# Channels by component in a graph network kernel: a half-width node product and a padded radial input

## The diff under test

The 192 vector channels are laid out by component (component outermost) in every table, on the host; the output is put back in the old order there. In this layout a slice of 128 columns of the sums holds two channel groups, and each slice of `wbig` is a 128 by 128 block diagonal, so a node block's product is four matmuls of 128 columns in place of four of 256. The product over the component is written component outermost, and its reduction reads across it. The radial input has 16 rows for each edge of a tile in place of 10, the last 6 zero.

```diff
-        prod = sb("prod", [P, U, MUL, 3])
+        prod = sb("prod", [P, U, 3, MUL])
...
-        emb_sb = rows_flat[0:10 * PER, 0:2 * COLS_IN].rearrange("p (h e) -> p h e", h=2)
+        emb_sb = rows_flat[:, 0:2 * COLS_IN].rearrange("p (h e) -> p h e", h=2)
-        fc1_bd = prod_flat[0:10 * PER, 0:PER * HID]
+        fc1_bd = prod_flat[:, 0:PER * HID]
...
-                sp.dma_start(fc1_bd[10 * j:10 * j + 10, HID * j:HID * j + HID], fc1).then_inc(s_in["weights"], 16)
+                sp.dma_start(fc1_bd[16 * j:16 * j + 10, HID * j:HID * j + HID], fc1).then_inc(s_in["weights"], 16)
...
-                            nc.scalar.activation(msg[:, r % 2, u, MUL * m:MUL * m + MUL],
+                            nc.scalar.activation(msg[:, r % 2, u, MUL * (m + 1):MUL * (m + 2)],
...
-                for c in range(4):
-                    ins = pe.matmul(ps[2 + b % 2][:, 0:D], turned[b % 2][:, P * c:P * c + P], wbig[:, c, :],
-                                    start=c == 0, stop=c == 3)
+                for n, c in enumerate((0, 2, 1, 3)):
+                    to = ps[2 + b % 2][:, P * (n // 2):P * (n // 2) + P]
+                    ins = pe.matmul(to, turned[b % 2][:, P * c:P * c + P], wbig[:, c, 0:P],
+                                    start=n % 2 == 0, stop=n % 2 == 1)
...
-                    s1 = g[:, :, MUL:D].rearrange("p u (i m) -> p u i m", m=3)
+                    s1 = g[:, :, MUL:D].rearrange("p u (m i) -> p u m i", m=3)
...
                         own.step(V.tensor_tensor(prod[:, u:u + 1, :, :], s1[:, u:u + 1],
-                                                 srt[:, one, SW + 1:SW + 4].unsqueeze(2).to_broadcast([P, 1, MUL, 3]),
+                                                 srt[:, one, SW + 1:SW + 4].unsqueeze(3).to_broadcast([P, 1, 3, MUL]),
                                                  ALU.mult))
...
-                    V.tensor_reduce(msg[:, r % 2, :, 3 * MUL:D], prod[:, :, :, :], mybir.AxisListType.X, ALU.add
+                    V.tensor_reduce(msg[:, r % 2, :, 0:MUL], prod[:, :, :, :].rearrange("p u m i -> p u i m"), mybir.AxisListType.X, ALU.add
                                     ).then_inc(k0["hot"], 1)
...
-    emb = np.zeros((EP, 10), np.float32)
-    emb[:E] = np.asarray(edge_attr_10)
+    emb = np.zeros((EP, 16), np.float32)
+    emb[:E, 0:10] = np.asarray(edge_attr_10)
...
-    x_pad[:N] = np.asarray(x)
+    x_pad[:N] = np.asarray(x)[:, PERM]
```

More of the change, by code:

```diff
@@ L48 @@
 SILU_NORM = 1.679177
+PERM = list(range(MUL)) + [MUL + 3 * n + m for m in range(3) for n in range(MUL)]
 assert NB == BG * NG and T % UT == 0 and T0 % UT == 0 and STEPS % 8 == 0 and NB - 1 == 8 * SIGN_STEPS
@@ L146, in build @@
         hot_w_flat = onehot_w[:, :, :, :].rearrange("p a u f -> p (a u f)")
-        prod_flat = prod[:, :, :, :].rearrange("p u i m -> p (u i m)")
+        prod_flat = prod[:, :, :, :].rearrange("p u m i -> p (u m i)")
         srt_flat = srt[:, :, :].rearrange("p t f -> p (t f)")
@@ L309, in _ @@
             for c in range(4):
-                sp.dma_start(wbig[:, c, :], w_big[c * P:(c + 1) * P, :]).then_inc(s_in["rows"], 16)
+                sp.dma_start(wbig[:, c, 0:P], w_big[c * P:(c + 1) * P, :]).then_inc(s_in["rows"], 16)
             for c in range(2):
@@ L1123, in _ @@
             alpha = (2.0 * MUL) ** -0.5 / 4.0
-            own.step(V.tensor_scalar(wbig[:, 0:3, :], wbig[:, 0:3, :], alpha, None, ALU.mult))
-            own.step(V.tensor_scalar(wbig[0:64, 3, :], wbig[0:64, 3, :], alpha, None, ALU.mult))
-            own.ordered(V.tensor_scalar(wbig[64:128, 3, :], wbig[64:128, 3, :], alpha * 3.0 ** -0.5, None, ALU.mult))
+            for c in (0, 1, 3):
+                own.step(V.tensor_scalar(wbig[:, c, 0:P], wbig[:, c, 0:P], alpha, None, ALU.mult))
+            own.step(V.tensor_scalar(wbig[0:64, 2, 0:P], wbig[0:64, 2, 0:P], alpha * 3.0 ** -0.5, None, ALU.mult))
+            own.ordered(V.tensor_scalar(wbig[64:128, 2, 0:P], wbig[64:128, 2, 0:P], alpha, None, ALU.mult))
             dve.sem_inc(s_wconst, 1)
@@ L1187, in _ @@
                     last = srt[:, bass.ds(UT * i + U * r + U - 1, 1), SW + 1:SW + 4].rearrange("p a m -> p (a m)")
-                    V.tensor_tensor(msg[:, r % 2, U - 1, 0:3 * MUL].rearrange("p (m i) -> p m i", m=3),
+                    V.tensor_tensor(msg[:, r % 2, U - 1, MUL:D].rearrange("p (m i) -> p m i", m=3),
                                     rows_buf[:, U * r + U - 1, 0:MUL].unsqueeze(1).to_broadcast([P, 3, MUL]),
                                     last.unsqueeze(2).to_broadcast([P, 3, MUL]), ALU.mult)
-                    V.tensor_reduce(msg[:, r % 2, :, 3 * MUL:D], prod[:, :, :, :], mybir.AxisListType.X, ALU.add
+                    V.tensor_reduce(msg[:, r % 2, :, 0:MUL], prod[:, :, :, :].rearrange("p u m i -> p u i m"), mybir.AxisListType.X, ALU.add
                                     ).then_inc(k0["hot"], 1)
@@ L1545, in by_lane @@
         return whole.reshape(P, -1)
-    emb = np.zeros((EP, 10), np.float32)
-    emb[:E] = np.asarray(edge_attr_10)
-    emb = emb.reshape(P, STEPS, PER, 10).transpose(2, 3, 1, 0)
+    emb = np.zeros((EP, 16), np.float32)
+    emb[:E, 0:10] = np.asarray(edge_attr_10)
+    emb = emb.reshape(P, STEPS, PER, 16).transpose(2, 3, 1, 0)
     dst_t = by_lane(dst, N - 1)
@@ L1555 @@
     x_pad = np.zeros((NP, D), np.float32)
-    x_pad[:N] = np.asarray(x)
-    w_big = np.zeros((2 * D, D), np.float32)
-    w_big[0:MUL, 0:MUL] = L0_gnn_w_00_0
-    w_big[D + 3 * MUL:2 * D, 0:MUL] = L0_gnn_w_11_0
-    for m in range(3):
-        w_big[MUL + m:D:3, MUL + m:D:3] = L0_gnn_w_10_1
-        w_big[D + MUL * m:D + MUL * (m + 1), MUL + m:D:3] = L0_gnn_w_01_1
+    x_pad[:N] = np.asarray(x)[:, PERM]
+    w_big = np.zeros((4, P, P), np.float32)
+    w00, w11, w01, w10 = (np.asarray(w) for w in (L0_gnn_w_00_0, L0_gnn_w_11_0, L0_gnn_w_01_1, L0_gnn_w_10_1))
+    for c, (upper, lower) in enumerate(((w00, w10), (w10, w10), (w11, w01), (w01, w01))):
+        w_big[c, 0:MUL, 0:MUL], w_big[c, MUL:P, MUL:P] = upper, lower
+    both = PERM + [D + n for n in PERM]
     arrays = {
@@ L1566 @@
         "attr_t": by_lane(edge_attr_4), "iw_t": by_lane(edge_weight), "ow_t": by_lane(edge_weight_n2),
-        "emb": emb.reshape(PER * 10, STEPS * P),
-        "w_big": w_big,
+        "emb": emb.reshape(PER * 16, STEPS * P),
+        "w_big": w_big.reshape(4 * P, P),
         "fc1": L0_gnn_fc_w1, "fc2": L0_gnn_fc_w2,
-        "gamma": np.asarray(L1_gnn_gamma)[None], "beta": np.asarray(L1_gnn_beta)[None],
-        "w_in_t": np.asarray(L1_gnn_W_in).T, "b_in": np.asarray(L1_gnn_b_in)[:, None],
-        "w_out_t": np.asarray(L1_gnn_W_out).T, "b_out": np.asarray(L1_gnn_b_out)[:, None],
-        "w_x2i": L1_gnn_W_x2i, "b_x2i": np.asarray(L1_gnn_b_x2i)[None], "w_h2h": L1_gnn_W_h2h,
+        "gamma": np.asarray(L1_gnn_gamma)[PERM][None], "beta": np.asarray(L1_gnn_beta)[PERM][None],
+        "w_in_t": np.asarray(L1_gnn_W_in)[PERM].T, "b_in": np.asarray(L1_gnn_b_in)[:, None],
+        "w_out_t": np.asarray(L1_gnn_W_out)[PERM].T, "b_out": np.asarray(L1_gnn_b_out)[:, None],
+        "w_x2i": np.asarray(L1_gnn_W_x2i)[:, both], "b_x2i": np.asarray(L1_gnn_b_x2i)[both][None],
+        "w_h2h": np.asarray(L1_gnn_W_h2h)[PERM][:, both],
     }
@@ L1584 @@
     r = run_bass_kernel_spmd(nc, [ins], core_ids=[0])
-    return r.results[0]["out_0"]
+    x2 = np.empty((N, D), np.float32)
+    x2[:, PERM] = r.results[0]["out_0"]
+    return x2
```

## What the kernel has to compute

```python
src = node_in[edge_src]
s0, s1 = src[:, :64], src[:, 64:].reshape(-1, 64, 3)
out0 = alpha * (einsum('ei,io->eo', s0 * a0, w_00_0)
                + inv_sqrt3 * einsum('eim,em,io->eo', s1, a1, w_11_0))
out1 = alpha * (einsum('ei,io,em->eom', s0, w_01_1, a1)
                + einsum('eim,io->eom', s1 * a0[:, :, None], w_10_1))
h = silu(edge_len_emb @ fc_w1 / sqrt(10)) * SILU_NORM      # 10 inputs, 64 hidden
messages = concatenate([out0, out1]) * (h @ fc_w2 / sqrt(64))
x = layernorm(x + segment_sum(messages, edge_dst) / 4)
```

## Where the time went without the edit

| | |
|---|---|
| profiled execution, its own time | 4360.9 us (span of the core 4359.2 us) |
| busy over the span | PE 3263.3, PEld 2386.3, VectorE 2900.2, ScalarE 1777.7, GpSimd 2971.3 us |
| stretch 600 to 1400 us (loop of the first layer), 800 us | PE 580.03, VectorE 702.90, ScalarE 531.01, GpSimd 609.23 us, DMA share 0.40 |
| in it, VectorE waited for gathered rows at L1137 | 81.2 us in 123 waits |
| in it, idle time of GpSimd before L521 put down to issue | 185.8 us in 610 gaps |
| stretch 1550 to 1600 us (node stage), 50 us | PE 45.34, VectorE 24.85, ScalarE 12.17 us, DMA share 1.03, 324 GB/s |
| product of the node stage, L809 | from 1461.4 to 1601.4 us, two instructions to a matmul |
| VectorE waited for L809 at L1262 | 55.0 us in 43 waits |
| radial stage, waits of ScalarE for L739 | 72.9 us in 55 waits |

### Profiler output for the unedited kernel

One profiled execution on the slowest core, in us unless ns is written; L12 is line 12 of the kernel. 1 busy time (PEld: TensorE's weight loads), 2 busy tenths in 40 slices (PEclk: granted clock), 3 DMA queues, 4 the chain that ended last, 5 costly groups with the idle time before them and its releaser, 6 DMA issues.

```text
span 4359.2 us, 73316 instructions
## 1 busy us (share of the span) xinstructions
PE 3263.3 (75%) x12521; PEld 2386.3 (55%) x12522; DVE 2900.2 (67%) x7383; ACT 1777.7 (41%) x5411; POOL 2971.3 (68%) x3056
## 2 busy tenths in 40 slices
PE   8857777777776787566666666588888888888788
PEld 3345555555555675455554455377777776455432
DVE  7578888888887564555555555466666665454468
ACT  7266666666666223333333333322222222232233
POOL 6567777777777227777777777777777777666611
PEclk9989999999999899878878888799999999898789
DMA  2045554333336772222222222377878877555754
GB/s 87 24 112 110 110 110 106 103 103 103 102 103 92 175 231 103 102 103 102 103 102 103 102 103 103 114 235 243 248 242 243 248 243 209 152 156 156 123 158 153
DMA packets 385094, 612.64 MB, mean 141 GB/s; under 512 B 180498, under 2 KB 206844, under 8 KB 384796
## 3 DMA queue, kind: packets, MB, share of 16 engines
q0 software_dynamic: 133632, 366.51, 29.8%
q1 hardware_dynamic: 251420, 245.67, 18.7%
HBM read 419.54 MB, written 192.40 MB: 140 GB/s over the span
## 4 chain that ended last, share of the span: by engine, by line
PE 26%; issue 21%; POOL 17%; DMA 15%; DVE 12%; ACT 4%; DVEq 3%; ACTq 1%; POOLq 1%; SPq 0%
POOL rows_buf L521 13%; DMA edge_rows<-rows_buf,idx_out 8%; PE ps L909 5%; PE ps L938 4%; PE ps L849 4%; PE ps L919 4%; DMA msg<-edge_rows 3%; POOL msg L472 2%; DMA rows_buf<-x_rows,idx_stage 2%; PE ps L809 2%; DMA rows_buf<-in_x,idx_stage 2%; PE ps L834 2%; ACT rows_buf L645 2%; DVE msg L1298 1%; POOL edge_rows L555 1%
## 5 line engine op out<-in xcount | busy, mean ns | idle before, releaser
L521 POOL DMA_INDIRECT rows_buf<-x_rows,idx_stage x928 | 957.7, 1032 | 368.1 <-issue 219.7
L521 POOL DMA_INDIRECT rows_buf<-in_x,idx_stage x928 | 907.3, 978 | 324.1 <-issue 275.2
L555 POOL DMA_INDIRECT edge_rows<-rows_buf,idx_out x928 | 914.3, 985 | 301.8 <-issue 200.6
L784 PE MATMUL ps<-rows_buf,onehot_w 128*128 128x256 f32 x1856 | 584.0, 397 | 364.6 <-DVE acc L1150 249.1
L645 ACT ACTIVATE rows_buf<-ps,srt 128x257 f32<-128x257 f32 x928 | 399.1, 476 | 794.9 <-PE ps L849 534.0
L614 ACT ACTIVATE msg<-rows_buf,srt 128x64 f32<-128x64 f32 x2088 | 523.8, 334 | 411.3 <-DMA rows_buf<-in_x,idx_stage 408.1
L909 PE MATMUL ps<-rows_buf,onehot_w 128*128 128x257 f32 x1856 | 504.4, 419 | 218.1 <-ACT onehot_w L675 165.3
L784 PEld LDWEIGHTS ps<-rows_buf,onehot_w 128*128 128x128 f32 x1856 | 339.3, 193 | 494.4 <-DVE acc L1150 312.9
L675 ACT ACTIVATE onehot_w<-onehot,srt 128x128 f32<-128x128 f32 x928 | 296.5, 390 | 758.1 <-DVE onehot L1414 737.6
L849 PE MATMUL ps<-acc,onehot 128*128 x1856 | 576.9, 467 | 3.2 <-ACT rows_buf L645 3.1
L786 PE MATMUL ps<-msg,onehot 128*128 128x256 f32 x1856 | 559.1, 383 | 0.0
(11 more groups left out here) (244 smaller groups left out, 4345.0 us busy)
## 6 DMA issues: line engine op xcount, KB each, us to landing
msg<-edge_rows SPq DMA_DIRECT2D x232, 516.0 KB, 4.9
edge_rows<-prod SPq DMA_DIRECT2D x104, 258.0 KB, 8.1
gate_parts<-msg SPq DMA_DIRECT2D x49, 512.0 KB, 3.3
srt<-gate_parts SPq DMA_DIRECT2D x49, 512.0 KB, 3.3
rows_buf<-in_x,idx_stage POOLq DMA_INDIRECT x928
edge_rows<-rows_buf,idx_out POOLq DMA_INDIRECT x928, 2.5
rows_buf<-x_rows,idx_stage POOLq DMA_INDIRECT x928
srt<-rec_list SPq DMA_DIRECT2D x464, 8.0 KB
```

The source lines that it names most:

```text
L521: pool.indirect_dma_start(out=rows_buf[:, U * r + u, 0:width], out_offset=None, in_=table, in_offset=bass.IndirectOffsetOnAxis(ap=idx_stag ...
L555: pool.indirect_dma_start(out=rows_dram, out_offset=bass.IndirectOffsetOnAxis(ap=idx_out[:, r, u:u + 1], axis=0), in_=rows_buf[:, U * r + ...
L784: pe.matmul(bank[:, 0:D], onehot_w[:, r % 2, u, :], rows_buf[:, U * r + u, 0:D], start=u % 2 == 0, stop=False, skip_group_check=True)
```

## Forecast, written ahead of the run

The prediction took GpSimd's gathers to pace the first loop, with VectorE becoming its limit, and TensorE to pace the node stage. It summed 4361.5 + 27 - 29 to about 4360 us, range 4326 to 4400 us.

## Measured

The kernel took 4312.0 us (median of 4 runs, 4307.4 to 4323.8), beside 4363.6 us for the kernel before (4 runs, 4358.7 to 4368.5).

The account below looks back on a forecast made before the run.

Parts of the forecast that it names:

- a loss in the first loop: First layer's loop: VectorE becomes the limit at 5.26 us a group; 232 groups at 0.1 us more plus jitter, about +27 us.
- a gain in the node stage: Node stage: narrower product instructions save 28 to 42 us over 49 blocks, counted as about 29 us because of DMA.
- gave the radial stage nothing: Radial stage: more bytes and rows but the same columns streamed, so no change in time was counted.
- GpSimd's gathers set its pace and VectorE has slack: First layer's loop: a group takes 5.16 us, of which VectorE waits 0.54 us for gathered rows.
- the size of the reduction's slowdown: First layer's loop: reading with a stride of 64 elements adds 0.64 us to each group's reduction.
- TensorE's product sets the pace: Node stage: TensorE limits at 2.16 us a block, with 4 transposes and 8 product instructions of 256 columns.
- DMA limits the gain: Node stage: blocks of zeros nearly saturate DMA, so about 29 us was counted out of 28 to 42 us.
- the 1.15 forecast: Node stage: eight product instructions of 128 columns take about 1.15 us in place of 1.73, or less if weight loads allow.
- The path to a slower kernel: First loop: the added 0.64 us lengthens each group by half or more, 75 us or more, about 4405 us; no separate chance.
- The prediction's other path: First loop: the reduction keeps its time, giving a kernel of 4333 us; no separate chance.

## Review

### Why the prediction was wrong

The prediction was 4360 us, in a range from 4326 to 4400; it took a loss in the first loop and a gain in the node stage to cancel and gave the radial stage nothing. The kernel took 4312.0 us in place of 4363.6.

**The main cause of the gain is two independent terms of 23 us each.** The first is the radial stage, which ended at 201.3 us in place of 224.6. In the kernel before with nothing changed but zero rows added up to 128, it ended at 201.3 us too, and the kernel took 4344.0 us beside 4367.3. What this bought is TensorE's clock: the radial product's instruction fell from 1062 to 592 ns. The second is the node product of half the width: with it alone put back at 256 columns, the stretch from the first loop to the second took 156.4 us, as before the change (156.9), in place of 133.8.

**The prediction put the radial stage at nothing: "more bytes and rows, the same columns streamed; I count nothing". This step failed, by 23 us.** The number of columns was right, the clock was not. With 80 rows TensorE streamed the product back to back (busy 77.84 us of the 80 from 20 to 100 us) and yet an instruction took 1062 ns and a weight load 337 ns, from first to last. With 128 rows they are 592 and 189 ns. In the kernel with 96 rows, a stretch with a granted clock of 0.66 has the slow times (median 1051 ns) and one at 1.00 the fast ones (593). With 80-row and 128-row instructions in turn, both took a mean of 644 ns where the clock was 1.00. So the 80-row stage ran at the lower of TensorE's levels, 1.2 GHz, from start to end, and what the padding bought is the upper one, 2.4 GHz, for most of the stage. The trace of the kernel before shows the same: its clock record begins with a rise to 1.00 at 204.5 us, behind the stage, and the 128-row instructions that follow the radial product took 1062 and 1051 ns ahead of that rise and 593 behind it. The 1.00 shown for the stage itself was no evidence, as no entry of the record lies in it. How TensorE's clock depends on the rows beyond these cases stays open.

The Trainium skill, "TensorE: Matmul & The Clock Gate", section "Seeing it yourself", warns of the clock events in a trace (HAM is its name for the block that sets TensorE's clock): "Don't fully trust per-event HAM data". Here the events themselves fit the durations, as the first came at 204.5 us, where the instruction fell to 593 ns; what misled was the 1.00 shown ahead of it, beside 337 ns for a weight load that takes 189 at the upper level.

The evidence was in the profile before. The product of the last node stage, with 128 rows and the same 512 columns, had a median of 593 ns there, beside 1062 for the radial one:

```profile
L981 PE MATMUL ps<-m_in,prod x196: 592/593/1220, 4165.2 to 4341.4; 128*128 128x512 f32 x196
```

ScalarE waited 72.9 us for the radial product; after the change that wait was 23.9 us. The stage gained less than TensorE did: TensorE's busy time in the first 200 us fell by 48 us (181.0 to 133.3), the stage by 23, because it then ran at the pace of the other engines. TensorE now waited for ScalarE (92.0 us before its weight loads), and one step took 1.46 us, GpSimd's 1.28 us and the handover.

**The loop of the first layer: forecast 27 us slower, measured 4.5 us faster, which is within the scatter.** That GpSimd's gathers set its pace and VectorE has slack was right. A second step failed, the size of the reduction's slowdown: it was scaled from another reduction with a step of 50 elements, which took 1655 ns against 986 in order, to 0.64 us more. It measured 1026 ns against 946, 0.08 us. That fits easily into the wait for gathered rows of 0.5 us in each group. With the reduction back in order the loop took 1209.5 us, no less. The other reduction sums 16 reads, this one 3. The size of the step does not explain the difference: with this one's step of 64 elements the 16-read reduction still took 1516 ns. The Trainium skill, "SBUF — State Buffer", section "Door 1: The DMA port swizzle (why `[64,N]` ≈ `[32,N]`)", says that each access that crosses to a new 16-byte line pays a penalty. The 16-read reduction agrees with it, at 0.66 ns an element over the one in order; the 3-read one, whose step of 256 bytes takes every read of a sum to another line, paid 0.1 ns an element, so how large the penalty is the measurement decides.

**The node stage: forecast 29 us, measured 23 us.** That TensorE's product sets the pace was right, and that DMA limits the gain fits the trace. Eight instructions fell from 1.73 to 0.89 us, lower than the 1.15 forecast, and a block from 2.16 to 1.33 us, which would be 41 us over 49 blocks. About 18 of those were not had. VectorE's work at the end of each group of 7 blocks stayed. A read of `x` landed 12.8 us after its issue in place of 6.6, among the writes of zeros, with the DMA share at 0.92 in place of 0.85, and VectorE waited 9.8 us for `x` where it had not waited before; in one place the chain of waits passes 12.01 us through such a read. TensorE's granted clock was lower in the stage as well, 0.81 against 0.92. How the 18 us divide no run shows, and none took the writes of zeros away.

The path to a slower kernel, in which VectorE's longer reduction held the gathers up, did not open, because the reduction hardly grew. The prediction's other path, a reduction that keeps its time and 4333 us, is nearly what came, with the radial gain on top: with the radial input alone put back at 80 rows, the kernel gained 22.7 us (4344.6 beside 4367.3).

### What to carry to other kernels

Compare the duration of each TensorE instruction with others of the same columns in the same profile before costing a change to its rows: here a factor of almost two at equal columns, in the weight load too, was a clock level, while the profile showed 1.00. A small contraction that streams for long and is waited for is worth a try with zero rows added; here 80 rows never left the lower level, 96 to 128 did. Price a strided reduction from one with the same number of reads to a result, not only a step of the same size, and charge it only what exceeds the engine's wait in that loop.

### What was not expected of the hardware

- TensorE stayed at its lower clock through 190 us of 80-row products, back to back for most of the time, and rose at 204.5 us, once a 128-row product had taken over. Zero rows on both operands were enough to have it rise within the radial stage, and so was every other instruction having 128 rows. The mean duration falls with the rows, as more of the stage is at the upper level: 733 ns with 96 and 688 with 112 (one profile of each), 670 and 677 with 128 in two kernels, against 1063 with 80; in each of them only 80 rows hold data.
- A product instruction of 128 columns, with its weight load, came every 0.11 us at the upper level (0.89 us for eight), half of the 0.22 us of 256 columns: down to 128 columns the weight loads set no floor.
- A reduction over 3 reads with a step of 64 elements cost 8% more than in order, one over 16 reads with the same step 54% more (1516 against 986 ns). The two differ also in the number of sums, and no run varied the number of reads alone, so that it is what matters is not shown.
